# Cross-attention and mixture-of-experts layer on 8 cores: the attention head rebuilt (centred queries first, reordered loads, Newton on VectorE, row-tiled scores in steps of eight heads)

## The edit

- One load brings x, the identity and the gate weights; then come Wq, the context together with Wk by key tile of 128 inputs, and Wv. Raw buffers 3 to 6 lie over these loads, and the load of unit 7 waits until all scores are done.
- The queries come first. x is only centred, not scaled by its standard deviation; the variance goes into the epsilon of the queries' norm instead. GpSimd is out of this path.
- The first key tile is projected whole in native fp32, behind the queries; the other two stay in three f32r passes, in halves.
- Newton moves from GpSimd to VectorE, in three batches (queries, first keys, the other two tiles together). The keys' fp16 high parts move from ScalarE to VectorE.
- The block-diagonal queries (filled with zeros) go; a score matmul takes 64 of the 128 rows, and two of them lie in the two halves of the array. A step is eight heads: 12 steps in place of 24, with two banks of scores each and one exponential of 800 columns.
- Sums over values are kept for four groups of heads to a bank, copied in three pieces, and turned in three. 5 warming matmuls in place of 7 at the start.

```diff
+    STEP = [((0, 1), 0), ((2, 3), 0), ((4, 5), 0), ((6, 7), 0), ((0, 1), 1), ((2, 3), 1)]
+    STEP += [((0, 1), 2), ((2, 3), 2), ((4, 5), 1), ((4, 5), 2), ((6, 7), 1), ((6, 7), 2)]
     STEPS = len(STEP)
...
+    PAIR = 2
+    OUT_GROUPS = [(0, 1, 2, 3), (4, 5), (6, 7)]
+    OUTS = len(OUT_GROUPS)
+    LAST_STEP = [max(s for s, (gs, _) in enumerate(STEP) if gs[0] in groups) for groups in OUT_GROUPS]
+    SB, PR, ACCS = 2, 3, 4
+    ITEMS = [("q", 0), ("k", 0), ("k", 1), ("k", 2)]
+    BATCHES = [range(0, 1), range(1, 2), range(2, 4)]
...
-            return [(q_blk[64 * h:64 * h + 64, pairs, h * N:(h + 1) * N], src[64 * h:64 * h + 64, :, 0:N]) for h in range(2)]
+            return [(q_t[:, pairs, :], src[:, :, 0:N])]
...
-            for k in range(KT):
-                sp.dma_start(c_t[:, k, :], ctx_t[:, k, :]).then_inc(c_in[k], 16)
-                sp.dma_start(w_k[:, k, :], w_kqv[0][:, k, :]).then_inc(wk_in[k], 16)
-                if k == 0:
-                    sp.dma_start(x_in_sb[:, :], x).then_inc(x_in, 16)
-                    sp.dma_start(id32[:, :], eye).then_inc(eye_in, 16)
-            for k in range(KT):
-                sp.dma_start(w_q[:, k, :], w_kqv[1][:, k, :]).then_inc(wq_in[k], 16)
+            sp.dma_start(head_sb[:, :], head).then_inc(head_in, 16)
             for i in range(2):
                 ks = slice(i * KT // 2, (i + 1) * KT // 2)
-                sp.dma_start(w_v[:, ks, :], w_kqv[2][:, ks, :]).then_inc(wv_in[i], 16)
-            sp.dma_start(gate_w[:, :, :], gate_t).then_inc(gate_in, 16)
+                sp.dma_start(w_q[:, ks, :], w_qv[0][:, ks, :]).then_inc(wq_in[i], 16)
+            for k in range(KT):
+                sp.dma_start(ck[:, k, :], ck_in[:, k, :]).then_inc(ck_landed[k], 16)
+            for i in range(2):
+                ks = slice(i * KT // 2, (i + 1) * KT // 2)
+                sp.dma_start(w_v[:, ks, :], w_qv[1][:, ks, :]).then_inc(wv_in[i], 16)
...
                 i, before = raw_index(u), raw_before(u)
+                if u == RAW:
+                    sp.wait_ge(scores_done, STEPS)
                 if before is not None:
                     sp.wait_ge(lo_made, before + 1)
                 elif i >= RAW:
                     sp.wait_ge(scores_done, STEPS)
+                elif i == RAW_V:
+                    sp.wait_ge(wv_lo_made, 2)
+                elif i == RAW_Q:
+                    sp.wait_ge(kq_done, 1)
+                elif i >= RAW_CK:
+                    sp.wait_ge(kq_done, len(ITEMS))
+                    sp.wait_ge(c_lo_made, 2)
...
-            layer_scale(rstd_xb, var_x, rstd_x)
-            nc.gpsimd.memset(q_blk[:, :, :], 0.0).then_inc(consts, 1)
...
+            def rsqrt_guess(b):
+                items = slice(BATCHES[b].start, BATCHES[b].stop)
...
             def exps(s):
+                rows, at = MT[STEP[s][1]][1], s % SB * PAIR
                 sc.wait_ge(scores_done, s + 1)
                 wait(sc, pv_done, s - PR + 1)
...
+            def newton_steps(b):
+                items, done = slice(BATCHES[b].start, BATCHES[b].stop), 5 * b
+                v, y = ms[:, items, :], guess[:, items, :]
+                dve.wait_ge(guess_made, b + 1)
+                wait(dve, rinv_made, b)
+                nc.vector.tensor_tensor(nt[0][:, items, :], v, y, ALU.mult).then_inc(newton, 1)
+                dve.wait_ge(newton, done + 1)
+                nc.vector.scalar_tensor_tensor(nt[1][:, items, :], nt[0][:, items, :], -0.5, y, ALU.mult, ALU.mult).then_inc(newton, 1)
+                dve.wait_ge(newton, done + 2)
+                nc.vector.scalar_tensor_tensor(nt[2][:, items, :], nt[1][:, items, :], 1.5, y, ALU.add, ALU.mult).then_inc(newton, 1)
+                dve.wait_ge(newton, done + 3)
+                y = nt[2][:, items, :]
...
+            def key_parts(p):
+                rows, t = ROWS[p], ITEMS[p][1]
+                src = kn[p % 3][0:rows, :].rearrange("p (h d) -> p h d", d=HD)
+                dve.wait_ge(kn_made, p + 1)
+                if t == 2:
+                    dve.wait_ge(tr_done, 2 * ITEMS.index(("k", 0)) + 2)
+                nc.vector.tensor_copy(stack(p)[0:rows, :, 0, :], src).then_inc(k_hi_made, 1)
+                dve.wait_ge(k_hi_made, t + 1)
+                nc.vector.tensor_tensor(stack(p)[0:rows, :, 1, :], src, stack(p)[0:rows, :, 0, :], ALU.subtract).then_inc(p_lo_made, 1)
+                dve.wait_ge(p_lo_made, p + 1)
+                nc.vector.tensor_copy(stack(p)[0:rows, :, 2:4, :].rearrange("p h s d -> p h (s d)"),
...
-            nc.vector.tensor_scalar(rstd_xb[:, 0:1], mv_x[:, 1:2], LN_EPS, None, ALU.add).then_inc(var_x, 1)
-            dve.wait_ge(rstd_x, 1)
-            nc.vector.tensor_scalar(xhat[:, :], x_in_sb[:, :], mv_x[:, 0:1], rstd_xb[:, 1:2],
-                                    ALU.subtract, ALU.mult).then_inc(xn_made, 1)
...
+            nc.vector.tensor_scalar(xhat[:, :], x_in_sb, mv_x[:, 0:1], None, ALU.subtract).then_inc(xn_made, 1)
+            nc.vector.tensor_scalar(sq_q[:, :, HD:HV], mv_x[:, 1:2].unsqueeze(2).broadcast_to([N, H, 1]), LN_EPS, RMS_EPS,
+                                    ALU.add, ALU.mult).then_inc(q_eps_made, 1)
+            nc.vector.tensor_copy(id16[:, :], id32).then_inc(id16_made, 1)
+            context_lo(0)
+            key_weights_lo(0)
             sums(0)
+            newton_steps(0)
+            normed(0)
+            context_lo(1)
+            key_weights_lo(1)
             sums(1)
...
+            query_lo()
+            newton_steps(1)
             value_weights_lo(0)
...
+            value_weights_lo(1)
+            normed(1)
+            key_parts(1)
             sums(2)
...
             sums(3)
+            newton_steps(2)
             normed(2)
...
+            key_parts(2)
             normed(3)
...
+            key_parts(3)
             evacuate(2, 0)
+            evacuate(3, 0)
             split_hi(1)
             split_lo(0)
             split_lo(1)
             split_hi(2)
             split_lo(2)
...
+            def project_first_keys():
+                t = 0
+                for k in range(KT):
+                    pe.wait_ge(ck_landed[k], 16)
+                    last = nc.tensor.matmul(projected(1), ck[:, k, D:D + MT[t][1]], ck[:, k, 0:D], start=(k == 0), stop=(k == KT - 1))
+                last.then_inc(kq_done, 1)
...
             def scores(s):
-                g, t = STEP[s]
+                gs, t = STEP[s]
                 r0, rows = MT[t]
-                if s < SB:
...
+                    pe.wait_ge(v_copied, 1)
+                elif s == 1:
+                    pe.wait_ge(kn_made, len(ITEMS))
+                if gs[0] == 0:
                     for r in range(2):
-                        pe.wait_ge(evacuated[r], t + 2)
+                        pe.wait_ge(evacuated[r], ITEMS.index(("k", t)) + 1)
                 wait(pe, probs_made, s - SB + 1)
-                for a in range(GH // 2):
-                    pair = GH // 2 * g + a
-                    last = nc.tensor.matmul(s_bank[0:rows, s % SB, a * 2 * N:(a + 1) * 2 * N], k_t[:, pair, r0:r0 + rows],
-                                            q_blk[:, pair, :], start=True, stop=True)
...
             last.then_inc(xt_done, 1)
             project_q()
+            project_first_keys()
+            project_k(1, range(KT // 2))
+            project_k(2, range(KT // 2))
+            project_k(1, range(KT // 2, KT))
             pe.wait_ge(id16_made, 1)
             stack_transposes(0)
+            project_k(2, range(KT // 2, KT))
             project_v(0)
+            project_v(1, range(KT // 2))
             stack_transposes(1)
+            project_v(1, range(KT // 2, KT))
             pe.wait_ge(consts, CONSTS_V)
             scores(0)
+            project_v(2, range(1))
+            stack_transposes(2)
             scores(1)
+            values(0)
+            project_v(2, range(1, 2))
+            scores(2)
             stack_transposes(3)
             values(1)
+            scores(3)
+            project_v(2, range(2, KT))
+            scores(4)
+            for s in range(2, STEPS):
+                if s == LAST_STEP[0] + 2:
+                    turn(0)
                 values(s)
+                if s + 3 < STEPS:
+                    scores(s + 3)
+            for b in range(1, OUTS):
+                turn(b)
+            keep_warm(8, g_bank[:, 1, :])
...
```

More of the change, by code:

```diff
@@ L20, with xattn_moe_program @@
 TOP_K = 6
+CONTEXT = 361
 GUESS_SCALE = -0.5 * math.log(2.0) / 2 ** 23
 GUESS_BIAS = 0.5 * math.log(2.0) * (127 - 0.043)
[L27 to L38, removed]
+def xattn_moe_program(nc, head, ck_in, w_qv, w_moe, out):
+    N, D = out.shape
+    _, KT, CW = ck_in.shape
+    M = CONTEXT
+    E = (head.shape[1] - D - P) // KT
     UNITS = w_moe.shape[0]
@@ L108, in xattn_moe_program @@
         carrier = sb("carrier", [1, 1])
-        raw = [sb(f"raw{i}", [P, KT, CHUNK]) for i in range(RAW)]
-        parts = [[sb(f"w_hi{i}", [P, KT, CHUNK], F32R), sb(f"w_lo{i}", [P, KT, CHUNK], F32R)] for i in range(3)]
```

(152 more changed lines are left out.)

273 lines of the change are left out of this document (93 added, 180 removed).

## The computation

```
def rms(t):  t * rsqrt(mean(t*t over 16) + 1e-6)
xn = layernorm(x)                                  # eps 1e-5, no weights
q  = rms(heads(xn @ Wq.T));  k = rms(heads(ctx @ Wk.T));  v = heads(ctx @ Wv.T)   # 32 heads of 16
x  = x + concat(softmax(q k^T / 4) v)
h  = layernorm(x)
s  = softmax(h @ gate.T)                           # 16 experts, the 6 highest keep their weight, the rest 0
y  = sum_e  s_e * ((silu(h @ Wg_e.T) * (h @ Wu_e.T)) @ Wd_e.T)    # every expert, 352 wide
out = x + y
```

## The kernel as it stood

| | before |
|---|---|
| time, median of 3 runs | 159.53 us (159.36 to 159.93) |
| span of the profiled execution, slowest core | 157.7 us (cores 153.9 to 157.7) |
| PE, DVE, ACT, POOL busy | 146.3, 124.9, 100.9, 17.3 us |
| Newton steps on POOL, first two items, in the chain of waits | 23.68 to 27.97 us and 28.11 to 33.10 us |
| transposes of the normalised x on PE begin, in the same chain | 13.28 us, for 0.93 us |
| the two key halves behind them | 3.46 us |
| HBM read | 38.79 MB, mean 247 GB/s |

### Its profile

How to read it: one execution, slowest core, us unless ns; L and a number is a source line. 1 busy time by engine, 2 the same in 40 slices (tenths; PEclk the granted TensorE clock), 3 DMA queues, 4 the chain that set the end, 5 groups by cost and what they waited for, 6 DMA issues and landing times.

```text
span 157.7 us, 2325 instructions; the slowest of 8 cores (153.9 to 157.7 us)
## 1 busy us (share of the span) xinstructions
PE 146.3 (93%) x871; PEld 98.3 (62%) x871; DVE 124.9 (79%) x148; ACT 100.9 (64%) x119; POOL 17.3 (11%) x50
## 2 busy tenths in 40 slices
PE   6377999978999989999999999999999999999992
PEld 2113357756755537777777777777777777777782
DVE  0079627869999378999998989989898989899331
ACT  3054246859578868999494949587795949490210
POOL 1062048871000010000000000000000000000000
PEclk9999999999999999999999999999999999999999
DMA  5799999998149999778999999999999992000001
GB/s 101 165 343 298 280 337 326 345 351 316 69 127 337 297 268 328 254 254 295 285 310 314 322 351 337 345 351 341 337 349 335 339 360 108 0 0 4 0 0 52
DMA packets 7396, 39.14 MB, mean 248 GB/s; under 512 B 942, under 2 KB 1782, under 8 KB 3162
## 3 DMA queue, kind: packets, MB, share of 16 engines
q1 hardware_dynamic: 7386, 39.00, 75.8%
HBM read 38.79 MB, written 0.20 MB: 247 GB/s over the span
## 4 chain that ended last, share of the span: by engine, by line
PE 80%; POOL 6%; DMA 4%; DVE 3%; ACT 3%; issue 2%; SPq 1%; POOLq 0%; ACTq 0%
PE g_bank L934 19%; PE u_bank L934 19%; PE y_bank L955 18%; PE acc_bank L832 4%; DMA x_in_sb<-in_x 4%; PE s_bank L815 4%; PE kq_bank L749 3%; PE at_bank L945 2%; POOL nt L340 2%; PE kq_bank L760 2%; DVE xhat L623 2%; PE kq_bank L779 2%; POOL nt L342 2%; PE at_bank L849 1%; PE tr_bank L798 1%
## 5 line engine op out<-in xcount | busy, mean ns | idle before, releaser
L534 DVE TENSOR_TENSOR w_lo<-raw,w_hi 128x2048 fp32r<-128x2048 f32 x33 | 74.5, 2283 | 0.1
L367 ACT ACTIVATE w_hi<-raw 128x2048 fp32r<-128x2048 f32 x30 | 55.4, 1915 | 0.0
L504 ACT ACTIVATE a_hi<-at_bank 128x400 fp32r<-128x400 f32 x11 | 5.5, 505 | 24.7 <-PE at_bank L945 24.7
L955 PE MATMUL y_bank<-w_hi,a_hi 128*100 128x512 f32 x40 | 15.8, 395 | 0.0
L955 PE MATMUL y_bank<-w_hi,a_lo 128*100 128x512 f32 x40 | 15.7, 394 | 0.0
L955 PE MATMUL y_bank<-w_lo,a_hi 128*100 128x512 f32 x40 | 15.7, 393 | 0.0
L934 PE MATMUL u_bank<-w_hi,h_hi 128*100 128x512 f32 x44 | 14.3, 406 | 0.0
L934 PE MATMUL g_bank<-w_hi,h_hi 128*100 128x512 f32 x44 | 13.8, 394 | 0.3 <-ACT h_hi L487 0.3
L420 ACT ACTIVATE probs<-s_bank 128x400 f32<-128x400 f32 (+1 forms) x24 | 11.7, 504 | 3.3 <-PE s_bank L815 1.5
L934 PE MATMUL u_bank<-w_lo,h_hi 128*100 128x512 f32 x44 | 13.7, 393 | 0.0
L934 PE MATMUL g_bank<-w_hi,h_lo 128*100 128x512 f32 x44 | 13.7, 392 | 0.0
(11 more groups left out here) (142 smaller groups left out, 218.3 us busy)
## 6 DMA issues: line engine op xcount, KB each, us to landing
raw<-in_w_moe SPq DMA_DIRECT2D x33, 1024.0 KB, 10.8
w_k<-in_w_kqv SPq DMA_DIRECT2D x4, 256.0 KB, 6.9
w_q<-in_w_kqv SPq DMA_DIRECT2D x4, 256.0 KB, 6.9
w_v<-in_w_kqv SPq DMA_DIRECT2D x2, 512.0 KB, 9.4
c_t<-in_ctx_t SPq DMA_DIRECT2D x4, 180.5 KB, 6.7
x_in_sb<-in_x SPq DMA_DIRECT2D x1, 200.0 KB
out<-x SPq DMA_DIRECT2D x2, 100.0 KB
id<-in_eye SPq DMA_DIRECT2D x1, 64.0 KB, 6.3
```

Of the source, the lines that this page charges most:

```text
L367: nc.scalar.activation(part(u, 0)[:, :, :], raw[raw_index(u)][:, :, :], ACT.Copy).then_inc(hi_made, 1)
L504: nc.scalar.activation(a_parts[j % 2][0][:, :, :].rearrange("p k t -> p (k t)"), at_bank[:, j % 2, 0:FT * N], ACT.Copy).then_inc(a_hi_made, 1)
L534: nc.vector.tensor_tensor(part(u, 1)[:, :, :], raw[raw_index(u)][:, :, :], part(u, 0)[:, :, :].bitcast(F32), ALU.subtract).then_inc(lo_mad ...
L955: last = nc.tensor.matmul(y_bank[0:N, :], a_parts[j % 2][a][:, f, :], part(u, b)[:, f, :], start=(j == 0 and f == 0 and n == 0), stop=(j = ...
```

## A guess before measuring

The prediction took TensorE to bound the kernel before and after, with the body unchanged. Its terms, 6 - 2.5 + 2 + 1 - 1.5 = 5 us saved, gave 154.5 us, range 151.0 to 157.8.

## Timing with the edit

The edit saved 2.5% of the run time.

The changed kernel takes 155.32 us (155.20 to 155.66, 4 runs) where the kernel before took 159.52 us: 4.2 us less, a ratio of 0.9746 with a 95% interval of 0.9720 to 0.9772. The spans of its cores in the profiled execution lie between 151.8 and 153.3 us (before, 153.9 to 157.7 us). Times are medians of the runs in the chip's faster state; one of the ten runs with Newton on GpSimd (172.88 us) and one of the seven of the kernel before beside the run with both parts undone (160.42 us) were in a slower one, and with these the two medians are 159.37 us, from which a later expectation takes its 4.1 us, and 159.66 us.

What follows compares the result with a forecast made beforehand.

Steps and rivals of the forecast that it cites:

- the earlier x: In the head, x loaded first and a shorter xhat start the queries some 6 us earlier, of which about 2.5 are paid back.
- 2 for the scores: In the attention scores, two 64-row matmuls side by side, at a pitch near half of 252 ns, gain 2 us.
- idle time that goes: In the head, 1 us of TensorE's 1.7 us of idle time goes.
- VectorE's longer chain: In the head, Newton and the keys' high parts on VectorE, a serial chain, cost 1.5 us of new waits on TensorE.
- The body decides nothing: In the expert body TensorE stays busy for 75.00 of 75 us; the first expert product's start, before at 58.77 us, counts.
- 2.5 us are paid back: In the head, about 2.5 us are lost because half of the first key tile no longer fills the wait for x.
- xhat takes about 0.6 us: In the head, xhat without GpSimd's scale and beside no large memset takes about 0.6 us, before 3.30 us.
- Newton off GpSimd is worth under 2 us: In the head, moving Newton off GpSimd is worth under 2 us by itself, as TensorE has little idle time there.
- The rival, unit 7's load behind the scores: In the body, unit 7's load waits for all scores, weights come late and the kernel ends near 161 us; slower 0.12.

Runs made afterwards that it cites:

- the run with both parts undone: The changed kernel with Newton on GpSimd and the attention loop in pieces of four heads: 161.75 us, ratio 1.0142 to the kernel before.

## Afterwards

### Why the prediction was right in its sum and wrong in its terms

The forecast was 154.5 us, 5 us faster, and 155.32 us came, 4.2 us faster. The main cause is that two parts shorten one chain through the head, and that the expert body behind it did not change. With the Newton steps put back on GpSimd the changed kernel took 159.29 us (4.0 us more), with the attention loop in pieces of four heads 157.72 us (2.4 us more), with both 161.75 us (6.4 us more). So they add, and what is left of the change, the new order of loads and products with the keys' high parts on VectorE, ends 2.2 us behind the 159.52 us that the kernel before took beside that run (ratio 1.0142, 1.0091 to 1.0193). That order is worth having only with Newton on VectorE: with it, and the loop in pieces of four, the kernel is 1.7 us ahead of the kernel before (157.72 against 159.44 us).

That the sum came near is luck in part. The forecast was 3.5 us for the earlier x, 2 for the scores and 1 for idle time that goes, less 1.5 for VectorE's longer chain. Undone in this order, the parts are 4.0 us for Newton and 2.4 for the loop, less 2.2 for the rest.

- **The body decides nothing, so the start of the experts counts: right.** TensorE is busy for 75.00 of 75 us from 70 to 145 us in both kernels; on the slowest core the first expert product starts at 53.94 us instead of 58.77 us, and from there to the last product it is 96.50 us instead of 96.08 us. The 0.4 us are spread over the body: a chunk of 512 hidden columns takes 8.68 us in place of 8.63 us, on every core. Why was not looked into.
- **x 6 us earlier is the largest gain, 3.5 us after 2.5 us are paid back: the step that failed.** x was transposed 6.9 us earlier, a little more than forecast, and the f32r passes of the keys started 4.0 us earlier (2.3 us on the median core). The 2.5 us were to be lost because half of the first key tile no longer fills the wait for x. 3.0 us were lost, but elsewhere: the whole first key tile took 3.0 us where half of it had taken 3.5 us, and the queries' products took 6.48 us in place of 4.35. What was left was booked as time of the end, but the passes then waited 1.4 us for the low parts of the key weights. VectorE starts on those when the context and key weights land at 13.75 us, whenever the queries come. With x held back by 2.9 us the kernel took 156.13 us: 0.8 us of the 2.9 us showed, and by the intervals (0.9718 to 0.9833 against 0.9720 to 0.9772) even that is not certain. The other 4.0 us of the lead were not taken back, and may show more. But with Newton and the loop undone the kernel is slower than the one before, although x still comes early.
- **xhat takes about 0.6 us without GpSimd beside it: right in size (0.49 us in place of 3.30 us).** The large memset of before was under way then; no run took it out alone, and the instruction now only subtracts where it subtracted and scaled.
- **Newton off GpSimd is worth under 2 us: right for the kernel before, wrong for the kernel that was changed.** In the kernel before, Newton on VectorE alone measured 159.60 us against 159.44 us: nothing, since VectorE had mostly other work to do while GpSimd ran (it waited 2.6 us for it in all), and TensorE's waits only moved. In the new order VectorE goes from the sums to Newton and to the normed keys with little in between: with GpSimd there it waited 7.9 us, in place of 4.2 us of its own steps and 0.8 us of waiting, and the last batch of keys came 3.45 us later on every core, counted from its first sum. The prediction priced the step in the old order and added it to the new one. On six of the eight cores another 1.3 to 1.7 us are TensorE's clock, which fell to 1.2 GHz behind a wait of 1.8 us. The Trainium skill's page "GPSIMD Engine Reference", section "1. Specifications", has GpSimd share its SBUF interfaces with VectorE, with contention where a VectorE instruction has two SBUF inputs. The traces agree with it: Newton operations on GpSimd took 0.23 to 0.27 us alone, and 0.82 to 1.11 us for three of the four that ran while VectorE made the low parts of the queries and of the value weights from two such inputs.
- **Scores: 2 us, from two 64-row matmuls side by side. The size was near, the cause was not.** Seven steps of the loop take TensorE 5.78 us. With full-row scores in the steps of eight they take 6.59 us, and the kernel 0.4 us more (155.68 us); two exponentials a step cost 0.2 us (155.51 us), both within the intervals. Cut into fours as well, the seven steps take 8.40 us and the kernel 2.4 us more. What the step of eight saves above all is change between the two kinds of matmul: sixteen value matmuls in a row took 0.48 us, twice eight 0.61 us; four full-row score matmuls 0.44 to 0.48 us, twice two 0.62 us. The Trainium skill's page "TensorEngine Tiling (Array Packing)", section "Key Properties", says that a change of tiling mode drains TensorE; by that rule fewer, longer runs are cheaper, and the trace agrees in direction. It does not show the drain itself, and part of the cost is there without a change of tile size: where the values are projected, the first 128x128 product behind 128x128 transposes is followed 0.31 us later, the next ones 0.23 to 0.24 us later.
- **VectorE's serial chain costs 1.5 us: too small a role.** It is not an extra wait but the head itself: from 14.67 us, when the context's low parts begin, VectorE waits for under 2 us in all up to the first output piece at 48.50 us. That is why what TensorE saves ahead of the keys pays only in part. What it saves in the loop behind them pays nearly in full (2.6 us in the loop, 2.4 us in time), but probably not much more is to be had there, as VectorE's splits of the first expert weights run beside the loop and end only 0.4 us before the first output piece.
- **The rival, unit 7's load behind the scores: did not happen.** Nothing was loaded from 45 to 50 us, but then the loads ran at 285 GB/s over the 75 us, and TensorE never waited for a weight.

Part of the gain is that of the slowest core alone. Over ten runs of the kernel before and four of the changed kernel the median core's span went from 156.0 to 152.4 us and the slowest core's from 157.2 to 153.2 us. The 0.4 us between the two drops are a smaller spread between the cores; what narrowed it was not tried.

### What to carry to other kernels

Price a part of a change in the order of work that it will stand in: Newton on VectorE was worth nothing in the old order and 4.0 us in the new one, because there VectorE, which works through its instructions in order, had little else to do while it waited. Earlier data is a gain only up to the next thing that the same chain waits for, so look up when that lands. Where two kinds of matmul alternate, longer runs of each can be worth more than a faster matmul.

### What the runs showed of the hardware that was not expected

TensorE's granted clock fell in the runs with Newton on GpSimd on almost all cores (mean 0.977 to 0.989 of full on 69 of the 72 cores of nine runs), in the profiled one behind waits of 1.8 and 2.3 us; in the changed kernel it was 0.997 or more on 31 of the 32 cores of four runs.

In the kernel before it fell too: 36 of the 80 cores of ten runs had a mean under 0.99. One core of its profiled run shows where: 0.52 of full between 10 and 15 us, behind a wait of 4.1 us for key weights. The cores near 0.967 took 157.0 us on average, those at 0.99 or more 155.9 us, but those near 0.977 only 155.3 us; so how much of the wider spread of that kernel is the clock is not shown.

And the first native fp32 products of the changed kernel took 6.48 us for the queries, where those of before took 4.35 us (3.60 us on six of the eight cores), though the profile's clock reads 1.00 there:

```profile
7.93 6.48 PE L769 MATMUL q_bank<-w_q,xt 128*100 128x512 f32 x8 [0.66 <-ACT xt L453]
17.46 4.35 PE L749 MATMUL kq_bank<-w_q,xt 128*100 128x512 f32 x8
```

On this core no wait for Wq is shown. These products start 0.85 us apart up to 12.3 us, and those of the first key tile 0.43 us apart from 14.25 us; in the kernel before the pace goes from 0.85 to 0.43 us behind 18.3 us. A factor of two is that of the clock's two levels, so the clock is the likelier cause, but it was not tried.
